# Second block on raw sums: group norm applied to the modes, last output tile bank by bank, three folded mixing products

**Profile.** How to read it: one execution, slowest core, us unless ns; L and a number is a source line. 1 busy time by engine, 2 the same in 40 slices (tenths; PEclk the granted TensorE clock), 3 DMA queues, 4 the chain that set the end, 5 groups by cost and what they waited for, 6 DMA issues and landing times.

```text
span 1668.5 us, 21365 instructions
## 1 busy us (share of the span) xinstructions
PE 1607.4 (96%) x7094; PEld 1289.8 (77%) x7094; DVE 1492.5 (89%) x1113; ACT 1227.5 (74%) x975; POOL 18.8 (1%) x26
## 2 busy tenths in 40 slices
PE   2999999999999999999998999999999999999888
PEld 1777777777777777777776888888888888888676
DVE  6999889889889889898888999999999999999757
ACT  4978778877887887888766777777777777788521
POOL 0000000000000000000000000000000000000021
PEclk9999999999999999999998999999999999999979
DMA  6898988888888988989886999999999999999500
GB/s 263 330 335 325 339 325 332 329 328 329 329 331 326 339 322 335 329 326 334 326 331 233 376 376 377 376 377 375 384 377 376 377 372 375 422 385 382 222 1 26
DMA packets 75266, 544.42 MB, mean 326 GB/s; under 512 B 8370, under 2 KB 8499, under 8 KB 9396
## 3 DMA queue, kind: packets, MB, share of 16 engines
q1 hardware_dynamic: 74964, 542.96, 85.7%
q10 hardware_dynamic: 288, 1.28, 0.2%
HBM read 543.15 MB, written 1.05 MB: 326 GB/s over the span
## 4 chain that ended last, share of the span: by engine, by line
PE 94%; DVE 3%; ACT 1%; issue 1%; DMA 1%; POOL 0%; SPq 0%; DVEq 0%; ACTq 0%; POOLq 0%
PE bank L924 28%; PE bank L926 28%; PE bank L925 28%; PE bank L943 2%; PE bank L954 2%; PE bank L949 2%; PE bank L959 2%; PE bank L1091 1%; PE bank L990 1%; DVE w_lo L645 1%; PE bank L1047 1%; PE bank L1119 1%; DMA store<-in_x 1%; PE bank L1054 1%; ACT w_hi L361 0%
## 5 line engine op out<-in xcount | busy, mean ns | idle before, releaser
L645 DVE TENSOR_TENSOR w_lo<-arena,w_hi 128x2048 fp32r<-128x2048 f32 x512 | 1153.1, 2285 | 102.1 <-ACT w_hi L361 101.9
L361 ACT ACTIVATE w_hi<-arena 128x2048 fp32r<-128x2048 f32 x512 | 965.4, 1909 | 126.8 <-PE bank L926 117.4
L924 PE MATMUL bank<-w_hi,x_hi 128*128 128x512 f32 x1536 | 644.6, 420 | 4.6 <-DVE w_lo L645 2.7
L926 PE MATMUL bank<-w_hi,x_lo 128*128 128x512 f32 x1536 | 601.3, 391 | 0.0
L925 PE MATMUL bank<-w_lo,x_hi 128*128 128x512 f32 x1536 | 599.9, 391 | 0.0
L924 PEld LDWEIGHTS bank<-w_hi,x_hi 128*128 128x128 f32 x1536 | 288.8, 188 | 85.0 <-DVE w_lo L645 17.2
L925 PEld LDWEIGHTS bank<-w_lo,x_hi 128*128 128x128 f32 x1536 | 289.0, 188 | 79.4 <-issue 23.1
L926 PEld LDWEIGHTS bank<-w_hi,x_lo 128*128 128x128 f32 x1536 | 288.6, 188 | 62.4
L924 PE MATMUL bank<-w_hi,o_hi 128*128 128x512 f32 x512 | 205.0, 400 | 10.8 <-DVE w_lo L645 10.8
L926 PE MATMUL bank<-w_hi,o_lo 128*128 128x512 f32 x512 | 201.9, 394 | 0.0
L925 PE MATMUL bank<-w_lo,o_hi 128*128 128x512 f32 x512 | 201.4, 393 | 0.0
(11 more groups left out here) (141 smaller groups left out, 823.5 us busy)
## 6 DMA issues: line engine op xcount, KB each, us to landing
arena<-in_L_conv_Wq SPq DMA_DIRECT2D x128, 1024.0 KB, 4.8
arena<-in_L_conv_Wk SPq DMA_DIRECT2D x128, 1024.0 KB, 4.8
arena<-in_L_conv_Wv SPq DMA_DIRECT2D x128, 1024.0 KB, 4.8
arena<-in_L_conv_Wo SPq DMA_DIRECT2D x128, 1024.0 KB, 4.8
store<-in_L_conv_kernel SPq DMA_DIRECT2D x1, 2048.0 KB, 14.7
store<-in_end_const SPq DMA_DIRECT2D x1, 1556.0 KB
store<-in_x SPq DMA_DIRECT2D x2, 512.0 KB, 7.2
store<-in_L_conv_bo ACTq DMA_DIRECT2D x1, 1024.0 KB, 9.1
```

The lines of the kernel that those rows point to most:

```text
L361: s_.activation(w_hi[:, g, :], ring[:, slot, :], ACT.Copy).then_inc(hi_done, 1)
L645: v.tensor_tensor(w_lo[:, slot, :], ring[:, slot, :], w_hi[:, g, :].bitcast(f32), ALU.subtract).then_inc(lo_done, 1)
L924: t_.matmul(acc, a_hi, hi, start=start, stop=False)
L926: last = t_.matmul(acc, a_lo, hi, start=False, stop=stop)
```

**Timings so far.**

| what | us |
|---|---|
| time, median of 3 runs (lowest, highest) | 1668.08 (1667.08, 1670.19) |
| the profiled execution's own time | 1670.29 |
| its span in the profile | 1668.5 |
| TensorE busy | 1607.4 (96%) |
| VectorE busy | 1492.5 (89%) |
| ScalarE busy | 1227.5 (74%) |
| mean granted clock of TensorE (1 is full speed) | 0.988 |

**Reference program.**

```python
def _gn(v, G=16, eps=1e-05):
    B_, H_, W_, C_ = v.shape
    g = v.reshape(B_, H_, W_, G, C_ // G)
    m = jnp.mean(g, axis=(1, 2, 4), keepdims=True)
    s = jnp.var(g, axis=(1, 2, 4), keepdims=True)
    return ((g - m) / jnp.sqrt(s + eps)).reshape(v.shape)

def _L1_conv_ref(x, kernel, conv_w, conv_b):        # x: (2, 64, 64, 32), kernel: 32 x 32 x 16 x 16, complex
    kmax = kernel.shape[-1]
    x_ft = jnp.fft.rfftn(x, axes=(1, 2))
    x_low = x_ft[:, :kmax, :kmax, :]
    filt_low = jnp.einsum('bijc,coij->bijo', x_low, kernel)
    pad1 = x_ft.shape[1] - kmax
    pad2 = x_ft.shape[2] - kmax
    x_filt_ft = jnp.pad(filt_low, ((0, 0), (0, pad1), (0, pad2), (0, 0)))
    x_filt = jnp.fft.irfftn(x_filt_ft, axes=(1, 2))
    x_conv = jnp.einsum('bhwc,co->bhwo', x, conv_w) + conv_b
    return jax.nn.gelu(x_filt + x_conv)

x = x + _L0_conv_ref(_gn(x), ...)    # first block: patch convolutions with Wq, Wk, Wv and Wo
x = x + _L1_conv_ref(_gn(x), ...)    # second block
return x
```

**Change tried.** Groups of the second block are no longer normalised before the transform. The grid products read the raw `x1`; the weights of the modes are multiplied by each group's scale, and the shift is added to the one mode that a constant has. The statistics read `x1` in SBUF and their steps stand between the first three twiddles. The last `Wo` tile is laid out and summed one bank after the other, and ScalarE copies each bank when it is complete. ScalarE writes `xp` directly from `x1` with scale and shift, in 16 operations. The bias products stand between the folds and the convolution. The first mixing product is halved by an addition as the two others are.

```diff
+ np.repeat(weight, 2, 1), (np.arange(TOK) % (GH * GW) == 0)[:, None], inv.reshape(128, -1),
+        GRID, MODES_BANK, GN_BANK = (4, 5, 6), 7, 0
...
             for n in range(NB):
-                act.wait_ge(bn_ready, 1 + n + 1)
+                act.wait_ge(mm_done, subs_before(O_LAST) + 2 * n + 2)
                 s_.activation(x1[:, bass.ts(n, 512)], bank[Y0 + n][:, :], ACT.Copy).then_inc(tail["x1"], 1)
             deviations(GN2 + GN_VAR, GN2 + GN_STEPS)
-            for g in range(1, G0, 2):
-                s_.activation(group_at(xg, g), group_at(x1, g), ACT.Identity,
-                              scale=g_inv[:, g:g + 1], bias=g_shift[:, g:g + 1]).then_inc(tail["xg_act"], 1)
-            act.wait_ge(tail["xg_dve"], G0 // 2)
-            act.wait_ge(tail["xg_act"], G0 // 2)
-            s_.activation(xp.rearrange("p (s c) -> p s c", c=C), xg.rearrange("p (c s) -> p s c", c=C), ACT.Copy
-                          ).then_inc(tail["xp"], 1)
+            for g in range(G0):
+                last = s_.activation(xp.rearrange("p (s c) -> p c s", c=C)[:, CG * g:CG * g + CG],
+                                     group_at(x1, g).rearrange("p (c s) -> p c s", c=CG), ACT.Identity,
+                                     scale=g_inv[:, g:g + 1], bias=g_shift[:, g:g + 1])
+            last.then_inc(tail["xp"], 1)
             for g in range(SG):
                 act.wait_ge(tail["cT"], g + 1)
                 s_.activation(xg_t[g][:, :], bank[5 + g % 2][:, :], ACT.Copy).then_inc(tail["cTs"], 1)
...
                 step(v.tensor_scalar(tmp, tmp, -0.5, 1.5, ALU.mult, ALU.add))
                 step(v.tensor_tensor(root if out_ is None else out_, root, tmp, ALU.mult))

-            def group_statistics(eps, sums, pe_before, act_before):
+            def group_sums(sums, pe_before):

                 n = CG * PIX // 2
                 dve.wait_ge(pe_step, pe_before + 1)
...
                 step(v.tensor_tensor(g_dev, bn[:, :, :, 1], g_mean.unsqueeze(2).to_broadcast([128, G0, 2]), ALU.subtract))
                 step(v.tensor_tensor(g_dev, g_dev, g_dev, ALU.mult))
                 step(v.scalar_tensor_tensor(g_sum, g_dev, float(n), bn[:, :, :, 2], ALU.mult, ALU.add))
+
+            def group_variance(eps, sums, pe_before):
                 dve.wait_ge(pe_step, pe_before + 2)
                 step(v.tensor_scalar(g_var, sums[:, 16:32], eps, None, ALU.add))
+
+            def group_inverse(act_before):
                 dve.wait_ge(act_step, act_before + 1)
                 inverse_root(g_inv, g_var, g_tmp)
                 step(v.scalar_tensor_tensor(g_shift, g_mean, -1.0, g_inv, ALU.mult, ALU.mult))
...
                 low(O_LAST, g)


-            dve.wait_ge(mm_done, TOTAL_SUBS)
             assert steps[0] == GN2
             for n in range(NB):
-                for g in range(G0 // NB):
-                    last = v.bn_stats(bn_of(n * G0 // NB + g), group_at(bank[Y0 + n], g))
-                last.then_inc(bn_ready, 1)
-            dve.wait_ge(bn_ready, 1 + NB)
-            dve.wait_ge(tail["x1"], NB)
-            group_statistics(1e-5, bank[Y0], 2, ACT_LN2)
-            for g in range(0, G0, 2):
-                normalise(xg, x1, g).then_inc(tail["xg_dve"], 1)
-
-            for n in range(8):
+                dve.wait_ge(tail["x1"], n + 1)
+                for g in range(n * G0 // NB, (n + 1) * G0 // NB):
+                    last = v.bn_stats(bn_of(g), group_at(x1, g))
+            last.then_inc(bn_ready, 1)
+            dve.wait_ge(bn_ready, 2)
+
+            def twiddle(n):
                 dve.wait_ge(tail["grid"], n + 1)
                 src = bank[GRID[n % 3]][:, :].rearrange("p (a g) -> p a g", g=PIX)
                 for dst, tw in ((p_cos, tw_c), (p_sin, tw_s)):
...
                                            tw.unsqueeze(1).to_broadcast([128, 8, PIX]), ALU.mult)
                 last.then_inc(tail["tw"], 1)

+            twiddle(0)
+            group_sums(bank[GN_BANK], 2)
+            twiddle(1)
+            group_variance(1e-5, bank[GN_BANK], 2)
+            twiddle(2)
+            group_inverse(ACT_LN2)
+            for n in range(3, 8):
+                twiddle(n)
+            by_group = lambda a: a.rearrange("p (g c a) -> p g c a", g=G0, c=CG)
+            v.tensor_tensor(mode_scale.rearrange("p (g a) -> p g a", g=G0), mode_w.unsqueeze(1).to_broadcast([128, G0, 2 * AB]),
+                            g_inv.unsqueeze(2).to_broadcast([128, G0, 2 * AB]), ALU.mult).then_inc(tail["weighted"], 1)
+
+            dve.wait_ge(tail["weighted"], 1)
             dve.wait_ge(tail["modes"], 1)
-            v.tensor_tensor(xmode.rearrange("p (c a) -> p c a", c=C), bank[MODES_BANK][:, 0:256].rearrange("p (c a) -> p c a", c=C),
-                            mode_w.unsqueeze(1).to_broadcast([128, C, 2 * AB]), ALU.mult).then_inc(tail["xw"], 1)
+            v.tensor_tensor(by_group(xmode), by_group(bank[MODES_BANK][:, 0:256]),
+                            mode_scale.rearrange("p (g a) -> p g a", g=G0).unsqueeze(2).to_broadcast([128, G0, CG, 2 * AB]),
+                            ALU.mult).then_inc(tail["weighted"], 1)
+            dve.wait_ge(tail["weighted"], 2)
+            v.scalar_tensor_tensor(by_group(xmode)[:, :, :, 0], g_shift.unsqueeze(2).to_broadcast([128, G0, CG]), constant_mode,
+                                   by_group(xmode)[:, :, :, 0], ALU.mult, ALU.add).then_inc(tail["xw"], 1)
             dve.wait_ge(tail["xw"], 1)
             xm = xmode.rearrange("p (n r) -> p n r", r=2)
             v.tensor_scalar(xneg, xm[:, :, 1], -1.0, None, ALU.mult)
...
                     a, b = dst[:, n * i:n * i + n], dst[:, MAC // 2 + n * i:MAC // 2 + n * i + n]
                     v.tensor_tensor(b, b, a, ALU.add).then_inc(tail["mac"], 1)

-            products(mac1, k_re, xm[:, :, 0:1], tail["mac"])
+            products(mac1, k_re, xm[:, :, 0:1], tail["mac_part"])
+            fold_halves(mac1, 1, 2)
             products(mac2, k_im, xneg.unsqueeze(2), tail["mac_part"])
-            fold_halves(mac2, 1, 2)
+            fold_halves(mac2, 1, 4)
             products(mac3, k_sum, xsum.unsqueeze(2), tail["mac_part"])
-            fold_halves(mac3, 2, 4)
+            fold_halves(mac3, 2, 6)

             by_fold = lambda a: a.rearrange("p (f o) -> p f o", f=AB)
             filt_of = filt.rearrange("p (o f r) -> p f o r", o=C, f=AB)
...
         @block.tensor
         def _(pe):

-            def group_means(dst, statistics, steps_before):
-                for n, src in enumerate((bn[:, :, :, 1], g_sum)):
-                    if n == 0:
-                        pe.wait_ge(bn_ready, statistics)
-                    else:
-                        pe.wait_ge(dve_step, steps_before + GN_SUM)
-                    for e in range(2):
-                        last = t_.matmul(dst[:, 16 * n:16 * n + 16], batch_mean, src[:, :, e], start=(e == 0), stop=(e == 1))
-                    last.then_inc(pe_step, 1)
+            def batch_sum(dst, src):
+                for e in range(2):
+                    last = t_.matmul(dst, batch_mean, src[:, :, e], start=(e == 0), stop=(e == 1))
+                last.then_inc(pe_step, 1)
+
+            def group_mean(dst, statistics):
+                pe.wait_ge(bn_ready, statistics)
+                batch_sum(dst[:, 0:16], bn[:, :, :, 1])
+
+            def group_deviation(dst, steps_before):
+                pe.wait_ge(dve_step, steps_before + GN_SUM)
+                batch_sum(dst[:, 16:32], g_sum)

             pe.wait_ge(const_in, 16)
-            group_means(bank[SQ], 1, 0)
+            group_mean(bank[SQ], 1)
+            group_deviation(bank[SQ], 0)

             for g in range(4):
                 pe.wait_ge(xn_ready, g + 1)
...

             def output(final=False):
                 def places(b):
-                    j, n = b // NB, b % NB
+
+                    n, j = (b // CH, b % CH) if final else (b % NB, b // NB)
                     return (bank[Y0 + n][:, :], o_hi[:, bass.ts(j, 128)], o_lo[:, bass.ts(j, 128)],
                             False, final and j == CH - 1)
                 return places
...
             pe.wait_ge(o_lo_ready, DIM)
             for u in range(SUBS):
                 blocks(O_LAST, u, output(final=True))
-                if u == 2:
-
-                    pe.wait_ge(v_row, DIM)
-                    pe.wait_ge(end_in, 16 * END_LOADS)
-                    for g in range(SG):
-                        t_.matmul(bank[g][:, :], ones, bias_q, start=True, stop=False)
-
-
-            pe.wait_ge(tail["x1"], 1)
-            group_means(bank[Y0], 1 + NB, GN2)
-
-

             def grid(n):
-                pe.wait_ge(tail["xg_dve"], n + 1)
-                pe.wait_ge(tail["xg_act"], n + 1)
+                pe.wait_ge(tail["x1"], max(n // 2, min(n, 2)) + 1)
                 need(pe, tail["tw"], n - 2)
                 for k in range(2):
-                    last = t_.matmul(bank[GRID[n % 3]][:, 256 * k:256 * k + 256], group_at(xg, 2 * n + k), grid_fwd, start=True, stop=True)
```

(44 more changed lines are left out.)

**After the run.** The edit hardly moved the run time (-0.33%).

| what | before | after |
|---|---|---|
| median in one comparison (us) | 1670.89 | 1664.99 |
| ratio after / before (95% interval) | | 0.9967 (0.9955 to 0.998) |
| the profiled execution's own time, and its span (us) | 1670.29, 1668.5 | 1665.63, 1663.8 |
| A: first matmul of the last output tile to first free TensorE slot behind it | 18.6 | 13.2 |
| B: from there to the weighting of the modes | 26.9 | 24.2 |

What follows compares the result with a forecast made beforehand. Behind the last output tile, in a 74 us serial tail, VectorE was to become the limit. The terms 3.6 + 8.4 - 0.3 - 0.5 = 11.2 us saved gave 1657 us, range 1652 to 1662.

Steps and rivals of the forecast that it cites:

- VectorE would be the limit: From the last output matmul to the weighting of the modes, VectorE's work bounds the stage: 18.5 us with a little waiting.
- strongest rival: TensorE, pausing between twiddles, stays at half clock from grid through channel sums; about 1680 us, chance 0.03 slower.
- its 14 and 13 us: Time added by half clock: some 14 us more in the first stage and 13 in the second.
- 0.5 us was set aside for the clock: Added because the granted clock stood at 0.79 and 0.86; the bias behind the thin folds may run at the lower level.
- The last tile ends 3.6 us earlier without the bias.: Last output tile: the bias matmuls leave it, so its last matmul comes 3.6 us earlier.
- Raw sums and interleaved statistics save 8.4 us.: Behind the last output matmul: grid products start at once on raw sums; 26.9 us become 18.5, saving 8.4 us.
- the forecast's terms make 15: VectorE behind the last matmul: 1.5 us last eviction and statistics, about 10.5 us twiddles, some 3 us small steps.
- in place of 3: Behind VectorE's twiddles, GpSimd's sums and the last fold take 3 us.
- The shift costs 0.3 us.: At the weighting of the modes: the shift added to the modes costs 0.3 us.
- Mixing is nearly a wash, 0.5 us.: Mixing: TensorE regains 3.6 us bias, loses 3.6 us channel sums; VectorE lasts as long as before; 0.5 us added.
- its 20.3 us were forecast well: VectorE in mixing: six products and three additions make some 20.5 us, the new addition about 2.3 us.
- The bias is worth its 3.6 us in the tile.: TensorE spent 3.6 us on bias matmuls in the last tile; moving them gains that there, and mixing gets 3.6 us back.

**Why the prediction was wrong: half of the gain did not come.**

The forecast was 1657 us (11.2 us less), in a range of 1652 to 1662; the change gave 1664.99 beside 1670.89 us, 5.5 us by the ratio. The step that failed is that VectorE would be the limit from the last output product to the weighting of the modes, a stage which was to shrink from 26.9 to 18.5 us. It took 24.2 us, 5.7 us more. Two smaller misses nearly cancelled, by luck: the last output tile gained 1.8 us more than forecast, and shift and mixing lost 1.5 us more.

The main cause is TensorE's clock. The statistics now stand between the first twiddles, so short products and short pauses (0.67 and 0.28 us) follow one another on TensorE, and 8.6 us behind the last output product its granted clock fell from 1.00 to 0.50 (1.2 of 2.4 GHz) and stayed there for 27 us. So TensorE was the limit: 15.5 us without a break of grid products and folds at half clock. With eight dense one-pass products (128 rows by 512 columns, results never read) added in those pauses, and nothing else, the clock stayed at 1.00 up to the last folds, the stage took 20.1 us and the kernel 1659.35 us (ratio 0.9943, 0.9924 to 0.9963), close to the forecast. With ten such products behind the pauses the clock fell as without them, and the stage took 28.8 us. What in that stretch brings the clock down stays open: the eight products fill the waits and also make the work there denser. In the kernel before, the clock fell at 1617.5 among the last folds, though TensorE had been busy without a break for 10 us, so a wait wasn't needed there. The Trainium skill, "TensorE: Matmul & The Clock Gate", section "HAM oscillation — how this bites in real kernels", tells of a kernel in which the wait for data between groups of matmuls brings the clock back to half, so that the next group starts slow. The kernel before agrees where TensorE waited for the statistics: its clock fell to 0.50 at 1597.0, 2.6 us into a wait. The fall in the kernel after doesn't fit so plainly: no wait ahead of it was longer than 0.67 us.

The forecast named this mechanism as its strongest rival, but priced it at everything or nothing: half clock from the first grid product to the last channel sum, 1680 us (its 14 and 13 us on top of 1657 would make 1684). What came lay between: half clock for 27 of the 50 us from the last output product to the last channel sum. Before, it was 20 of 50 us, and for 4.5 of these TensorE waited. Only 0.5 us was set aside for the clock in the sum.

Point by point:

- *The last tile ends 3.6 us earlier without the bias.* It ended 5.4 us earlier after its first product (18.6 to 13.2 us). Before, the clock had stood at 0.50 for 3.4 us behind the bias products, from 1586.8 to 1590.2; that spell went too, and at 0.43 us a matmul in place of 0.23 it was worth about 1.6 us.
- *Raw sums and interleaved statistics save 8.4 us.* They saved 2.7. The eight products in the pauses gave 4.1 more. The rest to the forecast, 1.6 us, is read from the trace of that kernel. VectorE took 15.9 us from the last output product to its last twiddle, where the forecast's terms make 15. From there to the weighting it took 4.2 us in place of 3: GpSimd's sums ended 2.2 us behind the last twiddle, and the last fold ran at half clock. VectorE's part holds four small steps on two SBUF tensors that took 0.52 to 0.65 us beside GpSimd's sums and 0.18 to 0.20 without them, 1.7 us in all; no run took this overlap away. The Trainium skill, "SBUF — State Buffer", section "Who interferes with whom", says that a VectorE instruction with two SBUF inputs contends with a GpSimd instruction that reads SBUF. The trace agrees: beside the same sums VectorE's reciprocal with one SBUF input kept its time (0.24 us, 0.25 before), and so did the twiddles, whose other input is in PSUM (683 and 684 ns).
- *The shift costs 0.3 us.* From the weighting to the first product it was 0.92 us before and 1.24 after.
- *Mixing is nearly a wash, 0.5 us.* It grew by 2.3 us with the shift. The channel sums lost their quarter, as forecast (14.31 to 10.73 us), but the bias ran at half clock, 7.1 us in place of 3.6. With three of its four products moved back to the last tile, mixing took 24.5 us, so 1.3 us of the growth were the bias at half clock; with all four in place and extra dense products beside the folds (bias 4.7 us) it took 24.5 us too. The other 1.0 us is VectorE's chain with the new addition: its 20.3 us were forecast well, but 3.84 us of sums on TensorE follow its first half-addition of the last product, more than was allowed.
- *The bias is worth its 3.6 us in the tile.* With three of the four products back there the kernel took 1665.29 us, no different. Replaced behind the folds by products 5 us shorter in all, it gave 1664.05 us, no gain that the intervals separate: TensorE then waited for VectorE, and the clock fell once more behind that wait.

**What to carry to other kernels.**

Where a serial tail interleaves engines, price TensorE at both clocks, and look at what stands ahead of each fall: here short products with waits of 0.67 and 0.28 us among the statistics stood ahead of 27 us at half clock. Work put into such a stretch can pay although it computes nothing: eight products of 0.23 us shortened the stage from 24.2 to 20.1 us and the kernel by about 4 us by the ratios (0.9943 against 0.9967, with intervals that overlap by 0.0008). And taking work off an engine that then waits for another isn't free of this: with bias products 5 us shorter, TensorE's last sums took 5.47 us, mostly at half clock, in place of 3.84.

**What was not expected of the hardware.**

- TensorE was busy for 27 us without a break, with grid products, folds and one-row products, and its clock stayed at 0.50; it rose at 1626, during the convolution. Dense products strewn among the folds didn't raise it either (20.0 us busy at 0.50).
- VectorE operations of 16 or 32 elements a partition, with both inputs in SBUF, took 0.52 to 0.65 us beside GpSimd's sums and 0.18 to 0.20 without them.
- In the kernel before, the clock fell twice while TensorE was busy without a break: 1.1 us behind four one-row bias products, and among folds that ran back to back. With three such bias products in the same place, moved back there, it didn't fall.
